# A four-layer graph network: the turned adjacency read from DRAM with exchanged addresses instead of turned on TensorE

### What does this kernel compute?

```python
def L0(h, mask, adj, W):        # attention
    s = (h @ W) @ h.T * adj
    return softmax(where(mask, s, -1e30)) @ h
def L1(h, adj, W, b, C):        # 8 heads of 16
    xt = h @ W[head] + b[head]
    scores = (xt @ C[head].T) @ xt.T
    return concat(tanh(scores * adj) @ xt)
def L2(h, adj, weight, ...):    # 5 gated (GRU) steps
    A = (adj != 0)
    for l in range(5):
        h = gru(A.T @ (h @ weight[l]), h)
    return h * mask
def L3(h, adj, W, b):           # convolution
    return adj @ (h @ W) + b
```

### Which lines change?

The load of ADJT is done by DMA, from the adjacency in DRAM, with rows and columns exchanged in the source's addresses. The stages `turn_adj` (TensorE) and `adj_t` (ScalarE) go. The first load of each slot is issued by SyncE at the start; each later one by ScalarE, just ahead of the stage `e_t`, once the weighting and the kept copy of the round before are done. `weigh_scores` and `keep_adj` wait for the transfer, `head_features` only for the attention weights' copy.

```diff
+            def load_turned(S, i):
+                g = i * (SLOTS * GROUP) + S.n * GROUP
+                with nc.allow_non_contiguous_dma(reason="rows and columns exchanged"):
+                    sp.dma_start(S.ADJT[:, :, :],
+                                 adj[bass.ds(g, GROUP), :, :].rearrange("b n m -> m b n"))\
+                        .then_inc(S.s_adjt, 16)
...
             for S in slots:
                 load_cap(S, 0)
+            for S in slots:
+                load_turned(S, 0)
...
-            def turn_adj(S, i):
-                pe.wait_ge(S.s_adj_in, 16 * (i + 1))
-                pe.wait_ge(S.s_et, i + 1)
-                turn(S.D, S.ADJ).then_inc(S.s_adjt_ps, 1)
...
             def head_features(S, i):
                 pe.wait_ge(S.s_hat, 2 * i + 2)
-                pe.wait_ge(S.s_adjt, i + 1)
+                pe.wait_ge(S.s_et, i + 1)
...
-            def adj_t(S, i):
-                act.wait_ge(S.s_adjt_ps, i + 1)
-                after(act, S.s_adjc, i)
-                act.copy(S.ADJT[:, :, :], S.D[:, :, :]).then_inc(S.s_adjt, 1)
...
+            def next_turned(S, i):
+                act.wait_ge(S.s_sc, GROUP * (i + 1))
+                act.wait_ge(S.s_adjc, i + 1)
+                if not isinstance(i, int) or i + 1 < ROUNDS:
+                    g = (i + 1) * (SLOTS * GROUP) + S.n * GROUP
+                    with nc.allow_non_contiguous_dma(reason="rows and columns exchanged"):
+                        act.dma_start(S.ADJT[:, :, :],
+                                      adj[bass.ds(g, GROUP), :, :].rearrange("b n m -> m b n"))\
+                            .then_inc(S.s_adjt, 16)
...
+                at(next_turned, second, n - 4)
                 at(e_t, second, n - 3)
...
+                at(next_turned, first, n - 3)
                 at(e_t, first, n - 2)
...
             def keep_adj(S, i):
-                dve.wait_ge(S.s_adjt, i + 1)
+                dve.wait_ge(S.s_adjt, 16 * (i + 1))
...
             def weigh_scores(S, i, b):
+                if b == 0:
+                    dve.wait_ge(S.s_adjt, 16 * (i + 1))
```

More of the change, by code:

```diff
@@ L109, in __init__ @@
         self.s_h3 = done("h3")
-        self.s_adjt_ps = done("adjt_ps")
         self.s_adjt = done("adjt")
@@ L288, in load_adj @@
                 after(sp, S.s_a01, i)
-                after(sp, S.s_adjt_ps, i)
                 sp.dma_start(S.ADJ[:, :, :],
@@ L560, in one_round @@
                 at(candidate_hidden, first, n - 4, 4)
-                at(turn_adj, second, n - 3)
                 at(heads, first, n - 3, 1)
@@ L625, in one_round @@
                 at(reset_hidden, first, n - 3, 2)
-                at(turn_adj, first, n - 2)
                 at(reset_input, first, n - 3, 2)
@@ L801, in one_round @@
                 at(gate_r, second, n - 4, 2)
-                at(adj_t, second, n - 3)
                 at(ha_t, second, n - 3, 1)
@@ L847, in one_round @@
                 at(normed, first, n - 2, 1, 1)
-                at(adj_t, first, n - 2)
                 at(gate_r, first, n - 3, 2)
```

### What does the profiler show before the change?

One profiled execution on the slowest core, in us unless ns is written; L12 is line 12 of the kernel. 1 busy time (PEld: TensorE's weight loads), 2 busy tenths in 40 slices (PEclk: granted clock), 3 DMA queues, 4 the chain that ended last, 5 costly groups with the idle time before them and its releaser, 6 DMA issues.

```text
span 1529.0 us, 30137 instructions
## 1 busy us (share of the span) xinstructions
PE 1452.3 (95%) x10506; PEld 1161.5 (76%) x10506; DVE 1236.1 (81%) x2930; ACT 1142.8 (75%) x2142; POOL 647.2 (42%) x873
## 2 busy tenths in 40 slices
PE   3679999999999999999999999999999999999995
PEld 1457887878787787878778787877887787888774
DVE  3578888888888888888888888888888888888753
ACT  1478878878887887887788788778877877877652
POOL 0033444444344444444444444544443454443442
PEclk8699999999999999999999999999999999999997
DMA  3010010010000001000000100000001001000000
GB/s 89 8 42 1 29 29 22 22 35 22 15 28 27 21 21 34 21 14 27 27 21 21 32 22 14 27 27 21 21 26 31 15 27 31 22 8 15 8 8 14
DMA packets 57671, 36.07 MB, mean 24 GB/s; under 512 B 2816, under 2 KB 53248, under 8 KB 57600
## 3 DMA queue, kind: packets, MB, share of 16 engines
q1 hardware_dynamic: 55728, 33.76, 7.6%
q10 hardware_dynamic: 1872, 1.38, 0.3%
HBM read 26.68 MB, written 8.45 MB: 23 GB/s over the span
## 4 chain that ended last, share of the span: by engine, by line
PE 88%; DVE 7%; ACT 2%; issue 2%; POOL 0%; ACTq 0%; DMA 0%; DVEq 0%; POOLq 0%
PE P L363 9%; PE P L481 9%; PE P L486 8%; PE P L487 7%; PE P L438 6%; PE P L450 4%; PE P L501 3%; PE P L498 3%; PE P L518 2%; PE P L516 2%; PE P L517 2%; PE P L515 2%; PE P L508 2%; PE P L494 2%; PE P L499 2%; PE P L524 2%
## 5 line engine op out<-in xcount | busy, mean ns | idle before, releaser
L909 POOL TENSOR_TENSOR ZH<-ZG,HT 128x512 f32<-128x512 f32 x160 | 205.5, 1284 | 489.4 <-ACT ZG L757 489.3
L904 POOL TENSOR_TENSOR HTL<-HT,HTH 128x512 fp32r<-128x512 f32 x160 | 205.2, 1286 | 222.6 <-DVE HTH L1135 191.5
L486 PE MATMUL P<-HTH,WHHH 128*128 128x512 f32 x480 | 219.3, 457 | 0.2
L487 PE MATMUL P<-HTH,WHHL 128*128 128x512 f32 x480 | 189.8, 395 | 0.0
L1083 DVE TENSOR_TENSOR SC<-P,ADJT 128x1024 f32<-128x1024 f32 x128 | 156.0, 1219 | 27.4 <-PE P L438 27.0
L757 ACT ACTIVATE ZG<-P,BRZ 128x512 f32<-128x512 f32 x160 | 109.8, 686 | 70.8 <-PE P L518 69.0
L738 ACT ACTIVATE SC<-SC 128x1024 f32<-128x1024 f32 x128 | 136.0, 1063 | 32.6 <-DVE SC L1083 31.2
L699 ACT ACTIVATE HA<-XA,SHIFT,RSTD 128x128 f32<-128x128 f32 x256 | 110.4, 488 | 51.6 <-POOL SHIFT L898 51.6
L752 ACT ACTIVATE R<-P,BRZ 128x512 f32<-128x512 f32 x160 | 109.1, 696 | 49.6 <-PE P L501 48.5
L1116 DVE SCALAR_TENSOR_TENSOR P<-P,BHH,R 128x512 f32<-128x512 f32 x160 | 119.1, 753 | 32.8 <-ACT R L752 31.5
L481 PEld LDWEIGHTS P<-A,H 128*128 128x128 f32 x1024 | 129.1, 192 | 21.5 <-ACT H L768 12.6
(11 more groups left out here) (120 smaller groups left out, 3811.2 us busy)
## 6 DMA issues: line engine op xcount, KB each, us to landing
XIN<-in_x SPq DMA_DIRECT2D x32, 256.0 KB, 3.1
ADJ<-in_adj SPq DMA_DIRECT2D x32, 256.0 KB, 2.9
CAP<-cap_dram SPq DMA_DIRECT2D x32, 256.0 KB, 3.4
out<-OUT SPq DMA_DIRECT2D x32, 256.0 KB, 2.5
SC<-in_w2t ACTq DMA_DIRECT2D x1, 320.0 KB, 3.0
B1R<-in_b1r ACTq DMA_DIRECT2D x1, 256.0 KB, 4.6
SC<-in_wiht ACTq DMA_DIRECT2D x1, 192.0 KB, 3.3
SC<-in_whht ACTq DMA_DIRECT2D x1, 192.0 KB, 4.8
```

Source lines behind the costliest of these rows:

```text
L486: pe.matmul(bank[:, :, :], WHHH[:, c, :], S.HTH[:, :, :], start=True, stop=False)
L487: pe.matmul(bank[:, :, :], WHHL[:, c, :], S.HTH[:, :, :], start=False, stop=False)
L904: pool.tensor_tensor(S.HTL[:, :, :], S.HT[:, :, :], S.HTH[:, :, :].bitcast(F32), ALU.subtract).then_inc(S.s_htl, 1)
L909: pool.tensor_tensor(S.ZH[:, :, :], S.ZG[:, :, :], S.HT[:, :, :], ALU.mult)\
```

### How long did it take before?

| | before |
|---|---|
| time, median of 2 | 1531.56 us (1529.99 to 1533.13) |
| the profiled execution's own time | 1531.13 us |
| its span in the profile | 1529.0 us |
| PE, PEld busy | 1452.3 us, 1161.5 us |
| DVE, ACT, POOL busy | 1236.1, 1142.8, 647.2 us |
| granted TensorE clock, mean | 0.979 |
| DMA, mean over the span | 24 GB/s |

### What was expected?

The prediction took the DMA engines to bound the changed kernel: 32 transfers of 82 us make 2,620 us, and some 80 us of filling and draining make 2,700 us, range 1,600 to 4,500.

### What happened to the run time?

Slower: a run takes 28.8% more time than it did.

| | before | after |
|---|---|---|
| time, median of 2 | 1531.56 us | 1973.57 us (1969.91 to 1977.22) |
| ratio, 95% interval | | 1.2878 [1.2851, 1.2905] |
| span of the profiled execution | 1529.0 us | 1975.1 us |
| granted TensorE clock, mean | 0.979 | 0.877 |

The page of the kernel after: busy time by engine, the DMA queues (packets, MB, share of 16 engines), and the chain that ended last.

A forecast was written before the change was run, and what follows sets the result against it.

The forecast's parts named there:

- The direction and the place of the wait: In the rounds: TensorE waits for the weighting behind the 82 us transfers; slower 0.87, within 2% 0.10, faster over 2% 0.03.
- The price of a piece: In the exchanged load on each DMA engine: 20 ns per 4 byte piece, estimated from 33 ns a packet; 82 us a transfer.
- each element became a packet: In the exchanged load: it moves 4 bytes at a time, 65,536 pieces for each slot and round, 4,096 per DMA engine.
- The window: From kept copy to next weighting the tile is free about 50 us; at most 44 us a transfer, 10.7 ns a piece, hides.
- The 14 us for the turnings: On TensorE: dropping 128 turnings, 32 overlapping sets of four at about 0.44 us, saves about 14 us, 0.9%.
- Other loads behind the pieces: On the DMA queues: other loads behind the transfers could add to any of the forecast times; no size given.

### Why was the prediction right in direction and wrong in size?

The forecast was 2,700 us, from transfers that bound the kernel; 1973.57 us were measured.

**Main cause.** A slot's turned adjacency now comes in 65,536 pieces of 4 bytes, which take 43.2 us, and the load is issued only 30 us of work ahead of its first use. VectorE waited 30 times, 366.6 us in all, for the transfer, and TensorE behind it; that is most of the 402 us that the rounds lost. With the load in rows (2.8 us) from the same places the kernel took 1530.08 us; with half the pieces (22.6 us), issued so that nothing stood behind them, 1538.93; with all the pieces, issued a round ahead into a tile that VectorE empties by a copy, 1595.85. So neither the pieces' number nor the changed order made the loss of the rounds (all the pieces, so issued, left 21.6 us of it), but a long transfer issued too late.

**The direction and the place of the wait were right.** The prediction had TensorE wait for the weighting of the head scores, which stands behind the transfer: 288.9 us of TensorE's waits are that.

**The price of a piece was the wrong term.** It was put at 20 ns, 82 us a transfer, so 2,620 of the 2,700 us, from the 33 ns that a packet of the load queue took before. It measured 43.2 us / 4,096 = 10.5 ns on each DMA engine. A packet's time in the record isn't its engine's pace: in the kernel after, ScalarE's 1,968,432 packets took 91.6% of 16 x 1975.1 us, 14.7 ns each, while one was finished every 10.5 ns of a transfer. Packets overlap (with all the pieces issued a round ahead that queue's took 112.5% of the 16 engines' span), so a sum of their times overstates the transfer. At 43.2 us, 32 transfers are 1,382 us, less than the kernel before, so the DMA engines did not bound the kernel as the sum had it: between two transfers 12 to 17 us passed without pieces, as each load was issued only behind the work that the one before had held up. That each element became a packet was right: 32 x 65,536 = 2,097,152 of the 2,100,480 packets under 512 bytes. The Trainium skill (page "DMA: Bandwidth & Descriptors", section "Rules for kernel authors") says that a transfer with a strided last dimension lowers to one descriptor per element; the trace agrees, with that count of packets.

**The window was wrong, and hid part of the first error.** The prediction set the tile free at the kept copy, some 50 us ahead of the next use, and took 10.7 ns a piece as the most that hides (for a round of 88 us; the same rows give 89.1, so 10.9 ns). By that rule the measured 10.5 ns would have hidden, and 1,517 us would have come out; that the direction was right is in part luck. In the middle of the kernel before, the first slot's tile is free for 34 us only (its kept copy ends at 903.2, its next weighting starts at 937.1 us), the second slot's for 46. And a load starts when its engine's order comes to it: the second slot's was issued 28.6 us after its tile was free. With the second slot's load issued as soon as its kept copy was done, its waits were gone, the round fell from 115.1 to 103.5 us and the time to 1797.2 us; the first slot's waits stayed.

**The 14 us for the turnings were not there.** With the load in rows, TensorE's 128 turnings and ScalarE's 32 copies were gone, yet the time was 0.9988 [0.9979, 0.9998] of before, under 2 us (1529.8 against 1529.0 us of span in the profiles). TensorE was busy 176.9 of 178 us in the middle of the kernel before and 176.1 without the turnings, with the round 89.1 us both times. In the chain of waits without the turnings TensorE holds 82% in place of 88, and VectorE, ScalarE and GpSimd 14% in place of 9: another path is nearly as long as TensorE's. Which of them sets the 89.1 us wasn't tried.

**Left out of the sum: the start.** Other loads behind the pieces were named but not priced. SyncE's queue was held 39 and 38 us by the first two transfers; with the fill that they delay, the first weighting came 44.1 us late.

The clock fell behind the waits and is no cause of its own. After a wait for the tile, from 947.4 to 964.7 us of the kernel after, it was granted at 0.72, between its two levels of 1.2 and 2.4 GHz, after TensorE had stood behind VectorE. With all pieces but no waits in the rounds it was 1.00 in the middle of the kernel. The rounds' 402.4 us less the 366.6 of waits leave 35.8, 2.3 us a round, for the clock and all else. TensorE's 10,378 instructions were busy 1537.8 us, against 1449.6 for as many with the load in rows; how much of that lengthened the rounds was not measured apart.

### What carries over to other kernels?

Price a transfer of single elements by measured landing time over pieces per DMA engine, not by the duration of packets, and compare it with the work between the instruction that issues it and its first use; the time for which the buffer is free is only an upper bound of that. A transfer much longer than its neighbours wants a tile of its own and an issue as far ahead as that allows. On the queue that issued it, put nothing behind it that an engine can't wait for.

### What was not expected of the hardware?

- An issue behind a long transfer of pieces on the same queue holds the issuing engine until shortly before that transfer lands: 18.3 us behind one of 21.2 on ScalarE, 39.2 and 38.1 us on SyncE, behind transfers of 65,536 pieces. A single one, with nothing in flight ahead, took 0.64 us.
- So half the pieces made the kernel slower than all of them (2089.27 against 1973.57 us), and exchanging the order of two issues gave 550 us back (1538.93).
- With the load issued a round ahead, VectorE's copy out of the loaded tile took 1117 ns in the median; the copy of the same size from the third tile took 416. In the trace all 29 slow copies (1.09 to 1.46 us) began inside a GpSimd multiplication (ZH<-ZG,HT, 1.28 us) and ended 0.3 us after it; the three quick ones (0.41 us) and all those from the third tile met no GpSimd instruction. In the kernel with the load in rows VectorE's comparison A<-ADJ shows the same: 15 of 32 took 1.55 us, each begun inside that multiplication, the others 0.42 us or less. So the slow ones go with GpSimd's work and not with the pieces; no run moved them apart to test it.
